# Cross-attention with a routed expert layer on one core: the second transposes of the next batch's normalised rows move to slot 1, two statistics move to the end of VectorE's iteration, and the residual additions move to other rounds

### Which function is being tuned?

```python
# x, ctx: (8, 512, 256); 16 heads of 16
def xattn(q, k, v, w_q, b_q, w_k, b_k, w_v, b_v, w_o, b_o):
    qh, kh, vh = heads(q @ w_q + b_q), heads(k @ w_k + b_k), heads(v @ w_v + b_v)
    score = einsum('bhqd,bhkd->bhqk', qh, kh) / sqrt(16)
    score = where(tril, score, -inf)
    attn = softmax(score, axis=-2)              # over the queries
    return merge(einsum('bhqk,bhkd->bhqd', attn, vh)) @ w_o + b_o

def ffn(x, gate_w, expert_w):                   # 8 experts, the best one of each row
    chosen = argmax(einsum('bsh,eh->bse', x, gate_w), axis=-1)
    return x + expert_w[chosen] @ x             # per row

x = x + tanh(g_xattn) * xattn(layernorm(x), ctx, ctx, ...)
x = x + tanh(g_ffn) * ffn(layernorm(x), gate_w, expert_w)
```

### What was edited?

TensorE's two sets of transposes of the normalised rows `xhat` of batch b+1 both stood in slot 0. The second set moves behind the scores of round 1, ahead of `times_v(f, 9)`. ScalarE's copy of its product moves from before the exponentials of (round 0, group 3) to before those of (round 1, group 0). VectorE's copy of the first product moves from group 1 to group 2 of round 0, and the inversion of the previous iteration's last sums from group 2 to group 1. Two of the four layernorm statistics (`bn_stats`) of the batch three ahead are computed at the end of VectorE's iteration, between its last maxima and the staging of the last projection, instead of in round 0 of the next iteration; for that one loop iteration on VectorE is written out. GpSimd's residual additions move from rounds 7 and 8 to rounds 1 and 2 of the same iteration, in all iterations but the first.

```diff
@@ GpSimd, iteration
-                    if rnd == 7:
+                    if rnd == (7 if first else 1):
                         residual(b, (0, 1))
-                    if rnd == 8:
+                    if rnd == (8 if first else 2):
                         residual(b, (2, 3))
@@ TensorE, iteration
                 scores(b, 0, False)
                 transpose_xhat(c, 0)
+                times_v(f, 8)
+
+                scores(b, 1, False)
                 transpose_xhat(c, 1)
-                times_v(f, 8)
-
-                scores(b, 1, False)
                 times_v(f, 9)
                 project(c, Q0)
@@ ScalarE, iteration
-                        if (rnd, g) == ((2, 3) if first else (0, 3)) and not last:
+                        if (rnd, g) == ((2, 3) if first else (1, 0)) and not last:
                             act.wait_ge(proj_filled[Q1], c)
                             copy(xhatT[:, 1, :], bank("xhat", 1, c), xhatT_filled[1], c + 1, xhatT_copied[1])
@@ VectorE
-                if at == ((2, 1) if first else (0, 1)):
+                if at == ((2, 1) if first else (0, 2)):
                     copy_xhatT(c, 0)
...
-                places = ((3, 2), (3, 3), (4, 2), (5, 1)) if first else ((0, 2), (0, 3), (1, 1), (1, 3))
+                places = ((3, 2), (3, 3), (4, 2), (5, 1)) if first else (None, None, (1, 1), (1, 3))
...
-                        elif g == 2 and not first:
+                        elif g == 1 and rnd == 0 and not first:
                             invert_z(b - 1, BATCH_ROUNDS - 1)
...
+                if ln and ahead:
+                    x_stats_of(b + 3, 0)
+                    x_stats_of(b + 3, 1)
                 if prep:
                     stage_second(b + 1, Q1)
...
-            with dve.Fori(1, B - 2) as b:
+            with dve.Fori(1, B - 3) as b:
                 iteration(b)
+            iteration(B - 3, ahead=False)
             iteration(B - 2, ln=False)
```

More of the change, by code:

```diff
@@ L957, in iteration @@
                 transpose_xhat(c, 0)
-                transpose_xhat(c, 1)
                 times_v(f, 8)
                 scores(b, 1, False)
+                transpose_xhat(c, 1)
                 times_v(f, 9)
@@ L1720, in finishing, with iteration @@
                     dest_of(f)
-            def iteration(b, first=False, ln=True, prep=True):
+            def iteration(b, first=False, ln=True, prep=True, ahead=True):
                 for rnd in range(BATCH_ROUNDS):
```

### What did one profiled run look like?

How to read it: one execution, slowest core, us unless ns; L and a number is a source line. 1 busy time by engine, 2 the same in 40 slices (tenths; PEclk the granted TensorE clock), 3 DMA queues, 4 the chain that set the end, 5 groups by cost and what they waited for, 6 DMA issues and landing times.

```text
span 440.6 us, 13090 instructions
## 1 busy us (share of the span) xinstructions
PE 394.4 (90%) x4094; PEld 231.4 (53%) x4094; DVE 333.7 (76%) x1062; ACT 321.0 (73%) x1150; POOL 213.0 (48%) x419
## 2 busy tenths in 40 slices
PE   3888999999999999999999999999988988959990
PEld 2354554564556455645564556454644545737870
DVE  4496879798979897889788979787988995642330
ACT  2277888787979797979787878797967796436740
POOL 5062381538344824571557164721451247675773
PEclk9998999999999999999999999999998999997996
DMA  7810231131113212320233021301030122476630
GB/s 248 255 61 2 69 92 36 49 97 45 55 50 92 55 41 55 88 73 23 60 83 96 10 56 30 96 0 21 27 98 0 44 69 50 148 224 190 191 116 26
DMA packets 41166, 34.37 MB, mean 78 GB/s; under 512 B 19718, under 2 KB 37263, under 8 KB 41136
## 3 DMA queue, kind: packets, MB, share of 16 engines
q1 hardware_dynamic: 36016, 24.10, 20.4%
q0 software_dynamic: 3456, 8.60, 5.5%
q10 hardware_dynamic: 1664, 1.32, 0.9%
HBM read 17.00 MB, written 10.57 MB: 63 GB/s over the span
## 4 chain that ended last, share of the span: by engine, by line
PE 67%; issue 11%; DVE 8%; POOL 6%; DMA 3%; ACT 2%; ACTq 1%; POOLq 0%; DVEq 0%; SPq 0%
PE scores_ps L855 16%; PE attn_ps L892 13%; PE misc_ps L747 11%; PE scores_ps L1033 6%; PE misc_ps L766 6%; PE misc_ps L779 6%; DVE neg_max L1464 4%; PE misc_ps L702 3%; PE scores_ps L871 2%; POOL out_x L682 2%; PE scores_ps L1015 2%; POOL v_scaled L620 2%; ACT probs L1178 1%; PE scores_ps L747 1%; DMA ctx_in<-in_ctx 1%
## 5 line engine op out<-in xcount | busy, mean ns | idle before, releaser
L1178 ACT ACTIVATE probs<-scores_ps,neg_max 128x192 f32<-128x192 f32 (+7 forms) x512 | 250.9, 509 | 63.6 <-DVE neg_max L1464 58.5
L1464 DVE TENSOR_REDUCE neg_max<-scores_ps 128x1 f32<-128x192 f32 (+7 forms) x512 | 207.4, 441 | 36.5 <-PE scores_ps L871 36.0
L1178 ACT ACTIVATION_READ_ACCUMULATOR probs<-scores_ps,neg_max 128x1 f32 x512 | 108.4, 212 | 0.0
L855 PE MATMUL scores_ps<-queriesT,keys 32*128 32x512 f32 (+7 forms) x1024 | 101.2, 445 | 6.2 <-ACT probs L1178 5.2
L604 POOL TENSOR_TENSOR z_parted<-head_half,z_inv 128x16 f32<-128x16 f32 (+1 forms) x80 | 17.0, 213 | 162.6 <-DVE z_inv L1471 162.3
L892 PE MATMUL attn_ps<-probs,v_scaled 128*32 128x512 f32 (+7 forms) x1024 | 80.4, 421 | 1.4 <-POOL v_scaled L620 1.4
L855 PEld LDWEIGHTS scores_ps<-queriesT,keys 32*128 32x128 f32 x1024 | 46.0, 184 | 47.3 <-ACT probs L1178 40.4
L620 POOL TENSOR_TENSOR v_scaled<-v_rows,z_parted 128x128 f32<-128x128 f32 x128 | 49.6, 403 | 16.3 <-POOL z_parted L604 12.6
L1033 PE MATMUL scores_ps<-expertT,hT 128*128 x156 | 43.8, 405 | 2.2 <-DVE x_ring L1817 0.8
L682 POOL DMA_INDIRECT out_x<-probs x30 | 29.4, 981 | 12.4 <-issue 7.0
L871 PEld LDWEIGHTS scores_ps<-causal_bf,mask_rows 32*128 32x128 bf16 x640 | 22.3, 93 | 24.2 <-issue 16.0
(11 more groups left out here) (197 smaller groups left out, 467.2 us busy)
## 6 DMA issues: line engine op xcount, KB each, us to landing
ctx_in<-in_ctx SPq DMA_DIRECT2D x8, 512.0 KB, 3.6
probs<-regions SPq DMA_DIRECT2D x30, 130.0 KB, 2.4
x_ring<-in_x SPq DMA_DIRECT2D x7, 512.0 KB, 3.7
keys<-stage SPq DMA_DIRECT2D x112, 32.0 KB, 2.1
queriesT<-stage SPq DMA_DIRECT2D x14, 256.0 KB, 2.4
expert_rows<-in_L_ffn_expert_w SPq DMA_DIRECT2D x1, 2048.0 KB, 13.6
x_ring<-regions SPq DMA_DIRECT2D x9, 130.0 KB, 2.1
regions<-padding ACTq DMA_DIRECT2D x4, 130.0 KB, 3.2
```

Of the source, the lines that this page charges most:

```text
L855: product = nc.tensor.matmul(score_columns(tiles[g] + m, queries(kb)), keys[h][rows, kb].rearrange("p s k -> p (s k)"), queriesT[h][rows, ...
L1178: nc.scalar.activation(probs[:, slot, g, 0:L], score_columns(n, L), ACT.Exp, bias=neg_max[:, slot, g:g + 1], accum_out=z_sum[:, slot, g:g ...
L1464: nc.vector.tensor_reduce(neg_max[:, blk % RING, g:g + 1], score_columns(n, queries(KEY_BLOCKS[blk % NKB])), AX_X, ALU.max, negate=True).t ...
```

### How long did it take before?

| | before |
|---|---|
| median of three runs | 439.8 us |
| profiled execution: its time, its span | 442.41 us, 440.6 us |
| granted TensorE clock, mean | 0.976 |
| TensorE busy | 394.4 us, 90% |
| VectorE busy | 333.7 us, 76% |
| ScalarE busy | 321.0 us, 73% |
| GpSimd busy | 213.0 us, 48% |

### Did it help?

The kernel now needs 0.57% less time.

| | before | after |
|---|---|---|
| median of 20 runs each | 439.1 us (437.44 to 441.91) | 437.09 us (435.61 to 439.22) |
| ratio, 95% interval | | 0.9943 (0.9925 to 0.9961) |
| profiled execution: its time, its span | 442.41 us, 440.6 us | 437.02 us, 435.2 us |
| one loop iteration, mean of five | 43.05 us | 42.72 us |

The change makes the kernel faster by 0.57% by the ratio, about 2.5 us; the medians lie 2.0 us apart.

The account below looks back on a forecast made before the run. The prediction took TensorE to bound the kernel. Of the 5.4 us wait most was to return, leaving 0.2 us an iteration, six times, 1.2 us gained: 438.5 us, with a range of 435.5 to 441.0 us.

Parts of the forecast that it names:

- The wait of 0.90 us returns: Second transposes, rounds 0 and 1: the wait for VectorE's copy goes, 5.4 us at most, and most of it returns.
- The gate at the fourth group: Scores of round 1: their fourth group needs group 1's exponentials, some 0.45 us sooner; TensorE waits some 0.7 us there.
- The projection 0.2 us sooner: Projection after ScalarE's copy: starts at about 156.5 instead of 156.67 us, 0.2 us an iteration, six times, 1.2 us.
- In rounds 0 and 1 the only real gap is the wait for the copy: TensorE, rounds 0 and 1: the only real gap is 0.90 us between the transposes, six times, 5.4 us in all.
- The two statistics: VectorE before staging the last projection: some 0.4 us each, barely fit its 0.85 us wait; staging has some 0.25 us to spare.
- The residual additions: GpSimd: the residuals fall into its idle time and are not on TensorE's path; no size given.

### Why was the prediction right in its range and wrong in where the gain came from?

**The main cause.** The kernel became faster by 0.57% by the ratio (medians 437.09 and 439.1 us) because the scores of round 2 no longer wait for the exponentials of round 1. With the second transposes moved behind the scores of round 1, those scores come sooner: VectorE takes their first maximum 3.77 us after the first transposes instead of 4.50 us, and their exponentials start 4.88 us after them instead of 5.37 us. The last exponentials that the scores of round 2 need are through 0.20 us before these scores begin; in the kernel before they were through 0.40 us after that point. Of these 0.60 us, 0.48 us are the head start of the exponentials, and 0.12 us come from the scores of round 2, which begin 7.02 instead of 6.90 us after the first transposes. So the stretch from the scores of round 2 to the next transposes takes 1.19 us instead of 1.63 us. With a different move of the same kind, only the product with the values placed behind the scores of round 1 and every set of transposes left in place, that stretch was 1.19 us too, though that kernel as a whole took 442.13 us against 440.63 us, as it lost 0.61 us ahead of it. In the full change, of the 0.44 us, 0.15 us is lost ahead of it, so that an iteration takes 42.72 us instead of 43.05 us; six of them make 2.0 us.

**The wait of 0.90 us returns: right, and more so than forecast.** The prediction held that of the 5.4 us which the second transposes waited for VectorE's copy most would come back as waits for exponentials and for ScalarE's copy. All of it came back. The scores of round 1 now stop 0.24 us for the exponentials of group 1, behind the six matmuls that could start, and the projection waits 0.20 us for the copy. The listed 0.24 us is not the whole price: from the start of these scores to the work behind them it is 2.12 us (151.57 to 153.69 us) instead of 1.30 us (154.80 to 156.10 us). From the first transposes to the projection it is 5.13 us instead of 4.98 us.

**The gate at the fourth group: right.** The prediction said that the scores of round 1 hang on the exponentials of group 1, and that these come earlier because the maximum of group 1 now goes ahead of the first copy. With that copy alone put back ahead of it, the wait grew from 0.24 to 0.75 us, the iteration from 42.72 to 43.24 us, and the kernel took 440.68 us against 440.14 us before: the whole gain was gone, though no transposes waited for a copy. In the rows everything behind the fourth group waits with it: the second transposes start 0.51 us later in that kernel. The Trainium skill, TensorE: Matmul & The Clock Gate, section The mechanism, says that matmuls start and end strictly in the order of the program; the trace agrees.

**The projection 0.2 us sooner: the step that failed.** The prediction let the projection start at about 156.5 instead of 156.67 us, 4.8 us after the first transposes. It starts 5.13 us after them, so this term, which was the whole forecast gain of 1.2 us (0.2 us in each of six iterations, taken from 439.8 us), has the wrong sign: a loss of 0.15 us an iteration. The exponentials of group 1 came as reckoned, 2.4 us after the first transposes. Two terms behind them were too small. From there to the second transposes the prediction had 1.1 us for the rest of the scores, and the rows show 1.28 us (152.41 to 153.69 us), so these transposes start 3.71 us after the first ones and not 3.5 to 3.6 us. And between the end of ScalarE's copy (154.38 + 0.58 = 154.96 us) and the projection (155.11 us) lie another 0.15 us, which the sum had at nothing. The Trainium skill, Perfetto Trace Analysis, section Per-instruction lifecycle, puts the travel of a semaphore update outside the time that a profile reports for an instruction; the 0.15 us here agree with that, though no row parts the travel from the rest of the handover. A sum of durations misses it.

**"In rounds 0 and 1 the only real gap is the wait for the copy": true there, and too narrow.** A second wait stood just behind, in round 2: sixteen matmuls that take 1.15 us when nothing holds them up took 1.59 us. The prediction put it at nothing, without a reason, and it is what the change took away. Thus the forecast of 438.5 us lies close to 437.09 us, and its sign was right, by luck: the gain is one that it had not looked for, +0.15 us and -0.44 us an iteration, with -0.03 us from the projection, where it had said -0.2 us. By the stretch that it reckoned with alone the kernel would have become slower, by an estimated 6 x 0.15 = 0.9 us.

**The two statistics: right that they fit, wrong that this was all.** VectorE's wait before it stages the last projection fell from 0.85 to 0.43 us and the staging was not late; they fit with room, not barely. But the prediction gave their move no part in the gain, and it was needed, together with that of the inversion: with the transposes moved and the statistics and the inversion left where they were in round 0, ScalarE waited 0.65 us for the maximum of group 2, the projection waited 0.41 instead of 0.20 us, and an iteration took 42.94 us, a third of the gain (439.18 us against 440.14 us). Which of the two carries how much stays open. The statistics moved by themselves brought nothing: 43.05 us an iteration, 440.25 us.

**The residual additions: right.** With them alone put back in rounds 7 and 8 the kernel took 437.52 us and 42.72 us an iteration, as the full change does. They are off TensorE's path in either place.

### What carries over to other kernels?

When work of the engine that sets the time is moved past the point where another engine gets its input, read both sides of the move: what the moved work waited for, and how much head start the other engine gains. Here the wait that was to be removed returned in full, and the head start, 0.49 us for the exponentials of round 1, paid for the change. A wait hidden inside a group of matmuls shows as a group that lasts longer than its like (1.59 against 1.15 us), not always as idle time before it; compare equal groups before believing that a stretch has no gap. For the same reason the listed idle time can understate a wait: 0.24 us were listed where the stretch of the scores of round 1 grew from 1.30 to 2.12 us. And check the order of the short jobs on the helper engine: one copy ahead of one maximum was worth 0.52 us an iteration.

### What did the runs show of the hardware that was not expected?

Part of a handover between engines stands in no duration: the projection starts 0.15 us after the end of ScalarE's copy in the rows (154.96 to 155.11 us), while the matmuls of the scores start only 0.05 us after the read of ScalarE's sum (152.36 to 152.41 us). That the two differ is seen; why isn't settled here.

The granted clock of TensorE fell in some executions and not in others, in stretches where the code is the same: 0.83 from 40 to 50 us in the profiled execution of the kernel before, 1.00 in that of the kernel after, and 0.96 from 108 to 153 us in that of the kernel where only the product with the values was moved, where an iteration took 44.82 us instead of 43.26 us ahead of it. In those 40 to 50 us TensorE was busy 9.75 of 10 us at the lower clock and 9.69 of 10 us at the full one; why one execution was granted less stays open. The Trainium skill, TensorE: Matmul & The Clock Gate, section What's actually happening, knows two levels of the clock, 1.2 and 2.4 GHz. The traces agree: in steps of 1 us, the granted clock of the kernel before was 0.50 from 41 to 43 us, 0.53 from 43 to 44 us and 1.00 from 44 us on, so the 0.83 is a mean of both levels. The same sixteen matmuls, first before, then after, took 1.94 us at the lower level and 1.07 us at the upper one:

```profile
41.02 1.94 PE L892 MATMUL attn_ps<-probs,v_scaled 128*32 128x128 f32 x16
```

```profile
41.05 1.07 PE L892 MATMUL attn_ps<-probs,v_scaled 128*32 128x128 f32 x16
```
